# A transformer layer with routed experts: host-laid inputs, scores in 64-row halves, maxima over 1024 columns, a ring of three PSUM banks

**Trace summary.** The page is one execution under the profiler, slowest core; times in us unless marked ns, Lnnn a source line. Parts: engine busy times, 40 slices in busy tenths (PEclk is TensorE's granted clock), DMA queues, the critical chain, the costliest instruction groups (busy, mean ns, idle before and its releaser), DMA issues.

```text
span 201.7 us, 2802 instructions; the slowest of 8 cores (194.4 to 201.7 us)
## 1 busy us (share of the span) xinstructions
PE 150.8 (75%) x864; PEld 84.7 (42%) x864; DVE 138.0 (68%) x476; ACT 88.3 (44%) x129; POOL 96.1 (48%) x164
## 2 busy tenths in 40 slices
PE   5599920843078999898999999889659669974940
PEld 1378500310033343344434445468458457843520
DVE  4659820897059989989899945439946962854863
ACT  2134022000046697565855697664338532333321
POOL 8714556032016479965342555245816913407730
PEclk9999985675559999999999999999979957995585
DMA  4820417422674303122100000059500002960003
GB/s 96 216 28 26 112 53 184 153 105 87 162 148 129 108 19 112 28 96 63 58 3 1 3 2 3 7 120 183 117 0 0 0 10 67 227 128 0 0 0 104
DMA packets 14699, 14.91 MB, mean 74 GB/s; under 512 B 5418, under 2 KB 11068, under 8 KB 14684
## 3 DMA queue, kind: packets, MB, share of 16 engines
q1 hardware_dynamic: 14684, 14.73, 28.9%
HBM read 12.47 MB, written 2.16 MB: 73 GB/s over the span
## 4 chain that ended last, share of the span: by engine, by line
PE 33%; DVE 24%; DMA 16%; SPq 12%; issue 5%; ACT 4%; POOL 3%; ACTq 0%; DVEq 0%; POOLq 0%
DVE psA L1185 8%; SPq L582 7%; PE psB L1015 6%; DMA probs<-bounce_c 6%; PE psO L1034 6%; PE psA L993 6%; DMA qs<-mrows 4%; SPq L601 4%; DMA bounce_k<-parts 3%; PE psM L885 3%; DMA wraw<-in_L_attn_Wqkv 2%; POOL al L549 2%; PE psM L890 2%; DVE qs L1374 2%; PE psB L879 2%
## 5 line engine op out<-in xcount | busy, mean ns | idle before, releaser
L1185 DVE CUSTOM_DVE_ANT_0 psA<-psA,mask 128x384 f32<-128x384 f32 (+3 forms) x113 | 53.1, 519 | 22.2 <-PE psA L993 21.5
L833 ACT ACTIVATE probs<-psB 128x1024 f32<-128x1024 f32 x40 | 40.6, 1027 | 29.0 <-PE psB L1015 28.9
L993 PE MATMUL psA<-ks,qs 125*128 125x384 bf16 (+3 forms) x113 | 29.5, 326 | 13.6 <-DMA ks<-bounce_k 9.0
L673 POOL TENSOR_SCALAR_AFFINE_SELECT probs<-probs 128x256 f32<-128x256 f32 (+2 forms) x72 | 25.8, 381 | 23.2 <-ACT probs L833 23.2
L1015 PE MATMUL psB<-qs,ks 128*128 128x512 bf16 (+3 forms) x128 | 24.8, 308 | 8.1 <-DMA qs<-mrows 8.1
L993 PEld LDWEIGHTS psA<-ks,qs 125*128 125x128 bf16 x113 | 9.5, 101 | 34.0 <-DVE mx L1185 17.3
L1034 PE MATMUL psO<-probs,v 128*9 128x512 f32 (+3 forms) x256 | 22.7, 435 | 0.0
L1015 PEld LDWEIGHTS psB<-qs,ks 128*128 128x128 bf16 x128 | 11.4, 100 | 16.5 <-DMA qs<-mrows 8.6
L549 POOL TENSOR_TENSOR al<-scratch,ah 128x512 fp32r<-128x512 f32 x10 | 13.2, 1333 | 10.5 <-ACT ah L858 10.4
L1185 DVE DVE_READ_ACCUMULATOR2_ANT mx<- 128x1 f32 x128 | 18.0, 141 | 0.0
L858 ACT CAST ah<-scratch 128x512 fp32r<-128x512 f32 x17 | 10.5, 618 | 11.7 <-POOL scratch L559 6.6
(11 more groups left out here) (191 smaller groups left out, 320.1 us busy)
## 6 DMA issues: line engine op xcount, KB each, us to landing
probs<-bounce_c SPq DMA_DIRECT2D x4, 640.0 KB, 9.9
qs<-bounce_q SPq DMA_DIRECT2D x8, 288.0 KB
ks<-bounce_k SPq DMA_DIRECT2D x8, 288.0 KB
scratch<-in_L_ffn_w SPq DMA_DIRECT2D x3, 512.0 KB, 6.8
probs<-bounce_c SPq DMA_DIRECT2D x4, 256.0 KB, 5.3
bounce_q<-parts SPq DMA_DIRECT2D x6, 128.0 KB, 4.5
bounce_k<-parts SPq DMA_DIRECT2D x6, 128.0 KB
x_in<-in_L_attn_x SPq DMA_DIRECT2D x2, 256.0 KB, 4.6
```

The lines of the kernel that those rows point to most:

```text
L673: return nc.gpsimd.affine_select(out=ap, in_=ap, compare_op=ALU.is_ge, fill=0.0, base=0, pattern=[[0, heads], [1, P]], channel_multiplier=-1)
L833: nc.scalar.activation(probs[:, j % 2, u, :], psB[(UNITS * j + u) % 2][:, :], ACT.Exp, scale=SCALE).then_inc(exp_done, 1)
L993: last = nc.tensor.matmul(bank[:, width * i:width * i + width], qs[0:MROW, g, T * h + P * qt:T * h + P * qt + P], ks[0:MROW, g, T * h:T * ...
L1185: last = nc.vector.tensor_tensor_reduce(out=scores_at, in0=scores_at, in1=mask[:, T - width:T], scale=1.0, scalar=MASKED, op0=ALU.add, op1 ...
```

**Old kernel.**

| quantity | value |
|---|---|
| time, median of 3 runs | 204.08 us (203.09 to 207.84) |
| span of the profiled execution, slowest core | 201.7 us |
| spans of the eight cores | 194.4 to 201.7 us |
| PE (TensorE matmul) busy | 150.8 us, 75%, 864 instructions |
| DVE (VectorE) busy | 138.0 us, 68%, 476 instructions |
| ACT (ScalarE) busy | 88.3 us, 44% |
| POOL (GpSimd) busy | 96.1 us, 48% |
| PE busy in 60 to 90 us, and in 90 to 120 us | 27.86 and 28.49 us of 30 |
| DVE busy in the same | 27.18 and 26.17 us |
| down product, its three passes (L879, L880, L881, psO) | 9.7, 9.0 and 8.7 us, 18 each |
| issue of a 128 KB store by SP, unhindered (L582) | 0.52 and 0.54 us |
| issue of a 288 KB load by SP, unhindered (L601) | 0.71 to 0.81 us |

**Task.**

```python
x = _layernorm(x + attention(x))            # x: [16, 512, 128], 16 heads of 8, causal, rotary q and k
x = _layernorm(x + experts(x))
# attention
scores = einsum('bhqd,bhkd->bhqk', rope(q), rope(k)) * 8 ** -0.5
weights = softmax(where(causal, scores, -inf)); out = weights @ v; out @ Wproj + bproj
# experts: 16 of width 64, the best 4 out of the best 2 of 4 groups, and one shared of width 128
c = softmax(x @ gate_w.T), kept only for the chosen four
y = einsum('tei,eid,te->td', silu(x @ w1) * (x @ w3), w2, c)
z = (silu(x @ ws1) * (x @ ws3)) @ ws2
return y + z
```

**Change tried.**

- The host gives x both as it is and turned, the q and k weights in the order of the rows, a second copy of them with the rotary pairs exchanged, one table of small constants, and the expert weights already in their SBUF layout. The turning of x, of the biases and of the gate on TensorE, and the rotary spread on VectorE, are gone. q, k and v come from plain float32 products.
- A head takes 64 contraction rows, 8 slots for each of its 8 values: six products of parts, one unused slot and one slot for maxima. Two heads stand one above the other in the 128 rows. The parts go from SBUF to SBUF, 12 transfers of 32 KB a group.
- The diagonal blocks' mask is a product of the identity with a bf16 mask, added into PSUM ahead of the scores. The maxima are plain reductions over up to 1024 columns, five units a group for eleven.
- The second pass, and all small transposes and products, take turns in a ring of three 512-column PSUM banks (psR). The exponentials are of 512 columns. The first pass has two 1024-column slots and runs 9 units ahead.
- One GpSimd select serves a unit of the causal zeroing.
- The down product is a single float32 pass, with no split of its operands. The reciprocal root is a GpSimd power.

```diff
-            sp.dma_start(rows, parts[:, side, n, :]).then_inc(bounced[side], 16)
-                    sp.dma_start(dst[0:KROWS, g, :], rows).then_inc(qk_loaded[g], 16)
+        def move_rows(engine, b, side, n, i, moved):
+            engine.wait_ge(part_ready[side][n], b + 1)
+            engine.wait_ge(rows_clear[b], 1)
+            slot, step, copies = (Q_SLOTS, K_SLOTS)[side][n]
+            own = P // GROUPS
+            for k in range(copies):
+                engine.dma_start((qs, ks)[side][b][slot + step * k:P:SLOTS, 2 * i:2 * i + 2, :],
+                                 parts[b][own * i:own * i + own, side, n, :]).then_inc(moved, 16)
...
+            for n in range(SPLIT):
+                move_rows(sp, 0, 0, n, 0, rows_loaded[0])
+            for side in range(2):
+                for n in range(SPLIT):
+                    move_rows(sp, 0, side, n, 1, rows_loaded[1])
+            set_ones(1)
+            load_mrows(0)
+            for side in range(2):
+                for n in range(SPLIT):
+                    move_rows(sp, 0, side, n, 2, rows_loaded[2])
...
+            for i in range(GROUPS):
+                for side in range(2):
+                    for n in range(SPLIT):
+                        move_rows(sp, 1, side, n, i, rows_loaded[GROUPS + i])
+                load_mrows(3 + i)
...
-                for i, h in enumerate(heads):
-                    last = nc.tensor.matmul(bank[:, width * i:width * i + width],
-                                            qs[0:MROW, g, T * h + P * qt:T * h + P * qt + P], ks[0:MROW, g, T * h:T * h + width],
-                                            start=True, stop=True)
+                def score(half, pair, qt, at, first_key, end_key, start):
+                    rows = slice(HALF * half, HALF * half + HALF)
+                    width = end_key - first_key
+                    return nc.tensor.matmul(slot[:, T * half + at:T * half + at + width], qs[b][rows, pair, P * qt:P * qt + P],
+                                            ks[b][rows, pair, first_key:end_key], start=start, stop=start or qt == TT - 1)
+                if u in (0, 2):
+                    pair = 2 * i + u // 2
+                    for half in range(2):
+                        nc.tensor.matmul(slot[:, T * half:T * half + T].rearrange("p (t k) -> p t k", t=TT), identb, mask4,
+                                         start=True, stop=False)
+                    for qt in range(TT):
+                        for half in range(2):
+                            last = score(half, pair, qt, P * qt, P * qt, P * qt + P, False)
...
-                    last = nc.vector.tensor_tensor_reduce(out=scores_at, in0=scores_at, in1=mask[:, T - width:T], scale=1.0,
-                                                          scalar=MASKED, op0=ALU.add, op1=ALU.max,
-                                                          accum_out=mx[:, j % G, h0 + i, qt:qt + 1])
+                if u in (0, 2):
+                    last = nc.vector.tensor_reduce(mxd[:, :, u // 2, :], slot.rearrange("p a (t k) -> p a t k", t=TT),
+                                                   AX_X, ALU.max)
+                elif u in (1, 3):
+                    nc.vector.tensor_reduce(mxo[:, :, u // 2, 3], slot[:, :, 0:3 * P], AX_X, ALU.max)
+                    last = nc.vector.tensor_reduce(mxo[:, :, u // 2, 1], slot[:, :, 3 * P:T], AX_X, ALU.max)
+                else:
+                    last = nc.vector.tensor_reduce(mxo[:, :, :, 2], slot.rearrange("p a (b k) -> p a b k", b=2), AX_X, ALU.max)
...
-                    nc.scalar.activation(probs[:, j % 2, u, :], psB[(UNITS * j + u) % 2][:, :], ACT.Exp,
-                                         scale=SCALE).then_inc(exp_done, 1)
+                    for half in range(2):
+                        act.wait_ge(ring_full, use_no("b", 2 * s + half) + 1)
+                        nc.scalar.activation(probs[:, j % 2, 2 * u + half, :], ring_bank("b", 2 * s + half)[:, :], ACT.Exp,
+                                             scale=SCALE).then_inc(ring_freed_act, 1)
...
-                product(psO[:, :], w2h[:, at], w2l[:, at], ah[m % PART_BUFS][:, :], al[m % PART_BUFS][:, :],
-                        start=first, stop=last).then_inc(y_added, 1)
+                nc.tensor.matmul(psO[:, :], w2c[:, at], hidden_values(m), start=first, stop=last).then_inc(y_added, 1)
...
+            def wait_ring(no):
+                if no >= RING:
+                    by_vector = USES[no - RING][0] in FREED_BY_VECTOR
+                    freed = ring_freed_vector if by_vector else ring_freed_act
+                    pe.wait_ge(freed, frees_before(no - RING + 1, by_vector))
```

More of the change, by code:

```diff
@@ L37 @@
 H, D = 16, 8
-G, HG = 4, 4
-NG = B * G
 TT = T // P
-assert H == G * HG and E == H * D and B == 2
+HALF = P // 2
+PAIRS = H // 2
+GROUPS = PAIRS // 2
+NQ = B * GROUPS
+SLOTS = 8
 SPLIT = 3
-KROWS = SPLIT * SPLIT * D
-MROW = P - SPLIT
 VCOLS = D + 1
@@ L82 @@
[L82 to L96, removed]
+assert H * D == E and B == 2 and D * SLOTS == HALF
@@ new lines @@
+Q_SLOTS = {0: (0, 1, 3), 1: (3, 1, 2), 2: (6, 1, 1)}
+K_SLOTS = {0: (0, 3, 3), 1: (1, 3, 2), 2: (2, 1, 1)}
+MAX_SLOT, MAX_STEP, MAX_ROWS = 7, 16, 4
+CHANNELS = [(4 * i + 2 * pair + half, d) for i in range(GROUPS) for half in range(2) for d in range(D) for pair in range(2)]
+CH = np.array([h * D + d for h, d in CHANNELS])
+CH_TURNED = np.array([h * D + (d ^ 1) for h, d in CHANNELS])
+S_BQK, S_BV, S_LESS, S_GATE = 0, 4, 5, 5 + NGRP * NGRP
+S_END = S_GATE + NEXP
+UNITS = 5
+STEPS = UNITS * NQ
+LEAD = 9
@@ new lines, in item_table @@
+def item_table():
+    at = {}
+    for j in range(NQ):
+        at[UNITS * j - 3] = [("m", j)]
+    for j in range(NQ - 1):
+        at.setdefault(UNITS * j + 9, []).append(("ta", j))
+    for step, one in ((25, ("tb", 0)), (26, ("tc", 0)), (29, ("td", 0)), (30, ("te", 0)), (36, ("ct", 0))):
+        at.setdefault(step, []).append(one)
+    return at
+ITEM_AT_STEP = item_table()
+ITEM_AT_CHUNK = {1: [("ta", 7)], 2: [("tb", 1)], 3: [("tc", 1)], 5: [("td", 1)], 6: [("te", 1)], 10: [("ct", 1)],
+                 12: [("ty", 0)]}
@@ new lines, with ring_uses, use_no, frees_before @@
+HIDDEN_AT_STEP = {36: 0, 38: 1}
+RING = 3
+def ring_uses():
+    uses = []
+    for s in range(-LEAD, STEPS):
+        if s >= 0:
+            uses += [("b", 2 * s), ("b", 2 * s + 1)]
+        uses += ITEM_AT_STEP.get(s, [])
+    for n in sorted(ITEM_AT_CHUNK):
+        uses += ITEM_AT_CHUNK[n]
+    return uses
+USES = ring_uses()
+FREED_BY_VECTOR = ("ta", "tc", "te")
+def use_no(name, n):
+    return USES.index((name, n))
+def frees_before(no, by_vector):
+    return sum((name in FREED_BY_VECTOR) == by_vector for name, _ in USES[:no])
@@ new lines, in prob_at, with is_shared @@
+def prob_at(hq, kt):
+    pair, half = divmod(hq, 2)
+    if kt == 0:
+        return 4 * pair + half, 0
+    if kt == 2:
+        return 8 + half, 256 * pair
+    return 4 * pair + 2 + half, 0 if kt == 3 else P
+PARTS_OF_SUM = (0, 1, 3, 2)
+CAUSAL_FOR_PART = (3, 4, 4, 5)
+def is_shared(m):
+    return m % NC1 == 0
+WEIGHT_AT = {3: [1, 2], 4: [3], 5: [4], 6: [5], 7: [6], 8: [7], 9: [8], 15: [10, 11], 16: [12, 13], 17: [14, 15], 18: [16, 17]}
+DOWN_AT = {3: [0], 4: [1, 2], 5: [3], 6: [4], 7: [5], 8: [6], 9: [7], 10: [8], 12: [9],
+           16: [10, 11], 17: [12, 13], 18: [14, 15, 16, 17]}
@@ new lines, with weighted_before @@
+LAST_CHUNK = max(*DOWN_AT, *WEIGHT_AT)
+WEIGHT_ON_VECTOR = (2, 11, 13, 15, 17)
+def weighted_before(m):
+    return sum(not is_shared(k) and (k in WEIGHT_ON_VECTOR) == (m in WEIGHT_ON_VECTOR) for k in range(m))
+WARM = (10, 10)
+CHOSEN_PARTS = [[(0, 4), (4, 8)], [(0, 1), (1, 3), (3, 8)]]
+S_BUFS, A_BUFS = 3, 6
+HIGH_AT = {4: 0, 9: 1}
+LOW_AT = {6: 0, 11: 1}
+XB_AT = {14: 0, 16: 1}
+SIDE_AT_STEP = {
+    26: [("norm1", 0, 0, 1)],
+    27: [("norm1", 0, 1, 2)],
+    28: [("norm1", 0, 2, 3)],
+    31: [("start", 0, 0, 4)],
+    32: [("groups", 0, 0, 3)],
+    33: [("groups", 0, 3, 5)],
+    34: [("experts", 0, 0, 4)],
+}
@@ L99 @@
+SIDE_AT_CHUNK = {
+    (3, 1): [("norm1", 1, 0, 2)],
+    (4, 0): [("norm1", 1, 2, 3)],
+    (7, 0): [("start", 1, 0, 4)],
+    (8, 0): [("groups", 1, 0, 5)],
+    (9, 0): [("experts", 1, 0, 4)],
+    (11, 0): [("norm2", 0, 0, 1)],
+    (13, 0): [("norm2", 0, 1, 3)],
+    (14, 0): [("norm2", 0, 3, 4)],
+}
+NORM2_STEPS = 4
+ROOT_AT_STEP, ROOT_AT_CHUNK = {27: (0, 0)}, {4: (1, 0), 13: (2, 1)}
 class Chain:
@@ L136 @@
[L136 to L179, removed]
@@ L182, in low_before @@
[L182 to L212, removed]
@@ L234, with layer_kernel @@
[L234 to L249, removed]
+def layer_kernel(nc, xt_in, x, wqk_in, wv_in, small_in, bproj, wproj, w1_in, w3_in, w2_in, cos_in, sin_in, ident_in, bits_in,
+                 ones_in, out):
@@ L258, in layer_kernel @@
         identf = sb("identf", [P, P])
[L259 to L262, removed]
+        bits = sb("bits", [P, 2 * P], BF16)
+        identb, maskb = bits[:, 0:P], bits[:, P:2 * P]
```

(194 more changed lines are left out.)

953 lines of the change are left out of this document (337 added, 616 removed).

**After the run.** The edit cost 5.0% of the run time.

The changed kernel takes 213.78 us (median of 4 runs, 212.37 to 216.04) against 204.08 us; the ratio is 1.050, 95% interval 1.035 to 1.065. It is slower by about 10 us. A ratio with an interval goes by those executions alone in which neither half of the cores ran longer at a lower granted clock, while every median is over all executions, so the two can differ a little. The profiled execution has a span of 210.6 us on its slowest core, against 201.7 us.

A forecast was written before the change was run, and what follows sets the result against it. It took transfers to bound the kernel before until 56.17 us, PE and DVE together to about 127 us, then PE by split float32 products. Sum: 204 - 22 (opening) - 6 (attention) - 7 (experts) = 169 us, range 158 to 184.

The forecast's parts named there:

- The opening: Start to second pass: transposes and DRAM bounce go, twelve SBUF transfers a group remain; second pass near 34 us, 22 us earlier.
- The attention: Second pass: maxima get cheaper, PE gets more and narrower matmuls; 8 us a group instead of nearly 9, minus 6 us.
- The sentence on waits for transfers queued on SyncE: Attention: waits at the ring and for transfers queued on SyncE keep the gain from being more than 6 us.
- The way to be slower: SyncE queue: about 105 row transfers at 1.3 us end at 155 us, kernel some 215 us; chance of slower 0.04.
- The maxima: Attention, on DVE: forty 1024-column maxima at about 1.2 us take 48 us for 71.1.
- The expert stretch: After attention: one float32 pass replaces the down product's three, 8 us on PE; the split goes too; minus 7 us counted.
- The 27.4 us for the three passes: Expert stretch: the down product's three passes were taken as 27.4 us in all, from the page's table.
- the 1.05 us of a float32 product: Expert stretch: float32 pass set at 1.05 us against 1.5, in 18 x (1.5 - 1.05), 8 us on PE.
- the load of the second sequence's router weights stays on the chain: Expert stretch: the 12.28 us load of weights for the second sequence stays, so only minus 7 us is counted.
- the 29 forecast for them: First and last stretch: minus 22 us for the opening and minus 7 us for the expert stretch.

**Why the prediction was wrong.**

The main cause: SyncE's program and TensorE's program form a loop. SyncE issues the q and k rows of the next group only after the maxima rows of an earlier one, and TensorE reaches the product that makes the next maxima rows only after it has had those q and k rows. Every group thus pays in series a load of maxima rows with the gap behind it (0.7 us), twelve issues (about 6.9 us), a landing (1.85 us) and the way through TensorE and ScalarE back to SyncE (3.9 us): 13.5 us, where TensorE is busy 9.8 us. Shown by moving five of the eight maxima loads behind one more group of rows in SyncE's program, with every transfer and every matmul kept: 190.9 us for 213.8, and a stretch of attention of 89.7 us for 113.5. The kernel before had them in that later place, with two row loads a group and not twelve.

- *The opening: second pass starts near 34 us, 22 us earlier.* Right. It began at 32.8 us for 56.2, with the DRAM bounce and the turning of x gone; no run separates the two.
- *The attention: 8 us a group, minus 6 us.* This step failed. The stretch took 113.5 us for 69.2, 44.3 us more. The price of a group was taken from what each engine has to do, and that figure was sound for the middle of the stretch: with the maxima rows issued by ScalarE a group takes 8.4 us, and with the expert weights rounded later too 8.0 us, TensorE busy 7.55 of it. It left out that the transfers of one group could not be issued while the group before was worked. The sentence on waits for transfers queued on SyncE was in the text, but no term of the sum had it. It could have been had from the programs: SyncE's wait for the maxima rows of group j-1 stands ahead of the rows of group j+1 (in the kernel before it was that of group j-2), and TensorE's turn of the maxima of group j stands behind the first scores of j+1.
- *The way to be slower: row transfers at 1.3 us each.* It gave 215 us, next to the measured 213.8, but by coincidence. Issues took 0.54 to 0.58 us; at that rate 12 + 1 of them make about 8 us a group, and in the better order they left a group at 8.0 us. SyncE was not full: it stood 55.3 us at the loads of maxima rows. With half of the row transfers left out the kernel took 193.2 us: inside the loop their number counts, and a turn took 9.7 us.
- *Not seen: the expert weights.* The prediction has no term for them. ScalarE waited 12.3 us for them, with the exponentials behind that wait. With the rounding moved five steps later alone the kernel took 205.8 us; with the maxima loads issued by ScalarE as well it took 184.0 us, against 190.35 us with that alone. The intervals do not part the kernel with the later rounding alone from the changed kernel, so the gain is likely and its size loose.
- *The maxima: 48 us of DVE for 71.1.* 51 us, nearly right, and worth nothing while DVE waited.
- *The expert stretch: 8 us of TensorE's time saved by the float32 down product, minus 7 us in all.* The direction was right, and from the last score product to the end it was 12.0 us shorter, but the term was counted from the wrong thing. The 27.4 us for the three passes added up records that overlap, and no row had the 1.05 us of a float32 product. At a clock of 1.00 the passes start 0.23 us apart, about 0.7 us for three, while eight float32 records, four products, take 3.71 us, 0.93 us each: at the same clock the single pass costs TensorE more. Without overlap the down products kept it busy 19.4 us before and 18.6 us after. What the trace shows as gained is mostly behind the last load of router weights, 20.1 us before and 13.2 us after. In the kernel before, the last three down products waited until 7.5 us after its landing, 5.5 us of that for GpSimd weighting hidden values and taking their low halves, and TensorE worked there at a mean granted clock of 0.53; in the changed kernel the first product behind the landing started 0.8 us after it and the clock was 1.00. No run tests this part by itself. That the load of the second sequence's router weights stays on the chain was right (10.79 us for 12.28).

So the first and the last stretch gained 35.4 us, more than the 29 forecast for them, and the attention term was off by 50 us, with the wrong sign. Of these 50 us the loop made about 24 (89.7 for 113.5 us with the order alone changed), the early rounding of the weights some 7.5 (86.8 for 79.3 us, with the maxima loads on ScalarE in both), and the rest is open. The Trainium skill, DMA: Bandwidth & Descriptors, section Issuing engines are not separate DMA queues, says that starting transfers from several engines saves only the sequencer's time for starting them. The trace agrees: the maxima loads gave the same gain from ScalarE as from SyncE in a better place, 190.35 and 190.85 us, so that saved time, eight issues of 0.64 us, added nothing that can be seen.

What stays open: the runs do not tell how the rest between 184 us and 169 us divides. With the maxima loads moved and the weights later, the second pass took 79.3 us where eight groups of 8 us were forecast; the clock stood at 0.50 until 42 us, and the first sequence's norm and router lie between the last groups, but no run prices either. Whether the float32 down product or the missing split shortened the end was not tried. The ring of three banks was not tried by itself.

**What to carry to other kernels.**

A static program on an engine that only issues transfers is a schedule like any other: for each wait in it ask what stands behind the wait, and whether the thing waited for needs it. Write the loop down as (what A waits for, what B issues next, what A needs of that), across the engines, before summing busy times. Here a group took 13.5 us by the loop and 8.0 us by its fullest engine once the loop was open. And where many small transfers replace a few large ones, each costs its issue in program order (here about 0.56 us, 0.62 us with the gap), so they should stand one whole stage ahead of the wait. A last lesson is on reading rows: mean durations of records that overlap must not be added up; take the distance of their starts.

**What the runs showed of the hardware.**

Two products of 64 rows, one on the upper and one on the lower half, run side by side. In the timeline of the kernel with only the order changed, at a clock of 1.00 (start us, us, engine, line, operation):

```profile
79.44 0.61 PE L784 MATMUL psA<-bits 128*128 128x512 bf16 x2
...
80.65 0.39 PE L816 MATMUL psR<-qs,ks 64*128 64x512 bf16 x2
```

Two mask products over all 128 rows take 0.61 us and start 0.23 us apart; two score products of 64 rows and as many columns take 0.39 us, as long as one of them alone, and start 3 ns apart. The Trainium skill, TensorE: Matmul & The Clock Gate, section The mechanism of its part on packing small matmuls, says that products in different row groups overlap; these rows agree. That this overlap is what kept the narrower matmuls cheap is likely, but no run tests it.

An idle time in each turn also slows what the idle engine does next. In the looped kernel TensorE had no product for 3.5 us of a turn, in which the granted clock fell from 1.00 to 0.50, and in the turn shown it stayed at 0.50 over the first 5 us of work. TensorE had 9.8 us of busy time in a turn, at a mean granted clock of 0.75, and 7.7 us at 1.00 for the same 85 matmuls once the loop was open. Some 2 us of its busy time in a turn came from the lower clock.

A float32 product of 128 x 128 by 512 columns is two records on TensorE and took 0.93 us in a row of four at a clock of 1.00; one pass of the split product, 0.23 us. So on TensorE the three passes were the cheaper form; what they cost besides is the making of the halves, which no run prices by itself.
